# A perceiver block on one core: w_cv's product split over two PSUM banks, LN moments by the aggregating operation, and r's low part moved

### What does this kernel compute?

```python
x = x + xattn(layernorm(x), ctx, ctx)      # 16 heads, softmax over 1601 keys, then W_O
x = x + rwkv(layernorm(x))
x = x + ffn(layernorm(x))                  # relu squared, ternary weights and a low-rank part

# rwkv, for its input x
h = LN1(x); xxx = h + (h - before(h)) * ts
k, v, r = xxx @ Wk.T, xxx @ Wv.T, sigmoid(xxx @ Wr.T)
x = x + r * wkv(time_first, k, v)          # a scan over the tokens
h2 = LN2(x); xxx2 = h2 + (before2(h2) - h2) * ts
kc, rc = xxx2 @ Wck.T, sigmoid(xxx2 @ Wcr.T)
out = x + rc * (relu(kc) ** 2 @ Wcv.T)     # Wcv: 256 x 1024
```

### What does the change do?

w_cv's product is written to two banks, one for each token tile: tile 0 in the bank that it had, tile 1 in the bank whose uses before and after are `CK 3` and the next group's `O`. TensorE signals each tile by itself; VectorE makes the two residual operations and the statistics tile by tile, 256 columns each, in place of 512. The mean and variance come from one `bn_aggr` for each tile, in place of six small operations (seven in the first LN), in all three LNs. In each pair the low part of r's product goes behind the third LN's transposes.

```diff
--- before.py
+++ after.py
@@ -1028,14 +1028,14 @@
 TRING = 4
 
 TUSES = ([("O", 0), ("Z1", 0), ("X", 0), ("X", 1), ("X", 2), ("Y", 0), ("Z2", 0), ("CR", 0)]
-         + [("CK", i) for i in range(NHP)] + [("CV", 0), ("Z3", 0)]
+         + [("CK", i) for i in range(NHP)] + [("CV", 0), ("CV", 1), ("Z3", 0)]
          + [("FC", i) for i in range(NHP)] + [("FP", 0)])
 TKINDS = ["O", "Z1", "X", "Y", "Z2", "CR", "CK", "CV", "Z3", "FC", "FP"]
 TCOUNT = {k: sum(u[0] == k for u in TUSES) for k in TKINDS}
 
 
 TBANKS = {
-    3: [("O", 0), ("X", 1), ("CR", 0), ("CK", 3)],
+    3: [("O", 0), ("X", 1), ("CR", 0), ("CK", 3), ("CV", 1)],
     1: [("Z1", 0), ("Y", 0), ("CK", 1), ("Z3", 0), ("FC", 2)],
     2: [("X", 0), ("Z2", 0), ("CK", 2), ("FC", 0), ("FC", 3)],
     0: [("X", 2), ("CK", 0), ("CV", 0), ("FC", 1), ("FP", 0)],
@@ -1080,7 +1080,7 @@
 
         x1, y, z, y2, xy, x2, res = (both(n, [P, GTT, D]) for n in ("x1", "y", "z", "y2", "xy", "x2", "res"))
         stats = both("tstats", [P, GTT, 6])
-        mv = both("tmv", [P, 7, GTT])
+        mv = both("tmv", [P, GTT, 2])
         veps = both("tveps", [P, GTT])
         rstd = both("trstd", [P, GTT])
         rn = both("rn", [P, 4, GTT])
@@ -1128,7 +1128,7 @@
             sems(n) for n in ("ln_stat", "ln_aggr", "ln_eps", "ln_rstd", "ln_out"))
         shifted, mixed, wkv, exps, squared, summed, stored = (
             sems(n) for n in ("shifted", "mixed", "wkv", "exps", "squared", "xy_in", "stored"))
-        NLN, NWKV, NEXP, NAG = 3, 22, 4, 6
+        NLN, NWKV, NEXP = 3, 23, 4
 
         def bank(s, kind, j=0):
             return ps[TRING * s + tail_bank(kind, j)]
@@ -1199,7 +1199,7 @@
                     r = rn[s]
                     base = 4 * g
                     pool.wait_ge(ln_rstd[s], NLN * g + 1)
-                    pool.tensor_tensor(r[:, 0, :], mv[s][:, 6, :], rstd[s][:], ALU.mult).then_inc(again[s], 1)
+                    pool.tensor_tensor(r[:, 0, :], mv[s][:, :, 1], rstd[s][:], ALU.mult).then_inc(again[s], 1)
                     pool.wait_ge(again[s], base + 1)
                     pool.tensor_tensor(r[:, 1, :], r[:, 0, :], rstd[s][:], ALU.mult).then_inc(again[s], 1)
                     pool.wait_ge(again[s], base + 2)
@@ -1383,33 +1383,27 @@
                     dve.wait_ge(full[s][kind], TCOUNT[kind] * g + j + 1)
                     return bank(s, kind, j)
 
+                def statistics(s, n, src):
+                    dve.bn_stats(stats[s][:, n, :], src[:, n, :]).then_inc(ln_stat[s], 1)
+
+                def aggregated(s, g, k):
+
+                    dve.wait_ge(ln_stat[s], (NLN * g + k + 1) * GTT)
+                    for n in range(GTT):
+                        dve.bn_aggr(mv[s][:, n, :], stats[s][:, n, :]).then_inc(ln_aggr[s], 1)
+                    dve.wait_ge(ln_aggr[s], (NLN * g + k + 1) * GTT)
+                    dve.tensor_scalar(veps[s][:], mv[s][:, :, 1], EPS, None, ALU.add).then_inc(ln_eps[s], 1)
+
                 def deviation(s, g, k, src):
-
-                    m = mv[s]
                     for n in range(GTT):
-                        dve.bn_stats(stats[s][:, n, :], src[:, n, :]).then_inc(ln_stat[s], 1)
-                    dve.wait_ge(ln_stat[s], (NLN * g + k + 1) * GTT)
-
-                    even, odd = stats[s][:, :, 1:3], stats[s][:, :, 4:6]
-                    dve.tensor_tensor(m[:, 0, :], even[:, :, 0], odd[:, :, 0], ALU.add).then_inc(ln_aggr[s], 1)
-                    dve.tensor_tensor(m[:, 1, :], even[:, :, 0], odd[:, :, 0], ALU.subtract).then_inc(ln_aggr[s], 1)
-                    dve.tensor_tensor(m[:, 2, :], even[:, :, 1], odd[:, :, 1], ALU.add).then_inc(ln_aggr[s], 1)
-                    dve.wait_ge(ln_aggr[s], (NLN * g + k) * NAG + 3)
-                    dve.tensor_scalar(m[:, 3, :], m[:, 0, :], 0.5, None, ALU.mult).then_inc(ln_aggr[s], 1)
-                    dve.tensor_tensor(m[:, 4, :], m[:, 1, :], m[:, 1, :], ALU.mult).then_inc(ln_aggr[s], 1)
-                    dve.wait_ge(ln_aggr[s], (NLN * g + k) * NAG + 5)
-                    dve.scalar_tensor_tensor(m[:, 5, :], m[:, 4, :], D / 4.0, m[:, 2, :],
-                                             ALU.mult, ALU.add).then_inc(ln_aggr[s], 1)
-                    dve.wait_ge(ln_aggr[s], (NLN * g + k) * NAG + 6)
-                    if k == 0:
-                        dve.tensor_scalar(m[:, 6, :], m[:, 5, :], 1.0 / D, None, ALU.mult).then_inc(y_out[s], 1)
-                    dve.tensor_scalar(veps[s][:], m[:, 5, :], 1.0 / D, EPS, ALU.mult, ALU.add).then_inc(ln_eps[s], 1)
+                        statistics(s, n, src)
+                    aggregated(s, g, k)
 
                 def scaled(s, g, k, src, dst, done):
 
                     dve.wait_ge(ln_rstd[s], NLN * g + k + 1)
                     for n in range(GTT):
-                        dve.tensor_scalar(dst[:, n, :], src[:, n, :], mv[s][:, 3, n:n + 1], rstd[s][:, n:n + 1],
+                        dve.tensor_scalar(dst[:, n, :], src[:, n, :], mv[s][:, n, 0:1], rstd[s][:, n:n + 1],
                                           ALU.subtract, ALU.mult).then_inc(done, 1)
 
                 def enter(s, g):
@@ -1426,7 +1420,7 @@
 
                 def enter_end(s, g, after):
 
-                    dve.wait_ge(y_out[s], 3 * g + 3)
+                    dve.wait_ge(y_out[s], GTT * g + GTT)
                     if after:
                         dve.wait_ge(full[s]["Z3"], g)
                     dve.wait_ge(again[s], 4 * g + 4)
@@ -1551,13 +1545,18 @@
                 def channel_out(s, g):
 
                     dve.wait_ge(free[s]["CR"], g + 1)
-                    dve.scalar_tensor_tensor(crs[s], cr[s], 1.0, in_two(take(s, g, "CV")),
-                                             ALU.add, ALU.mult).then_inc(free[s]["CV"], 1)
-                    dve.wait_ge(free[s]["CV"], g + 1)
-                    dve.wait_ge(summed[s], g + 1)
-                    dve.scalar_tensor_tensor(x2[s][:], crs[s], 0.5, xy[s][:], ALU.mult, ALU.add).then_inc(wkv[s], 1)
-                    did(s, g, 22)
-                    deviation(s, g, 2, x2[s])
+                    for n in range(GTT):
+                        b = take(s, g, "CV", n)
+                        dve.scalar_tensor_tensor(crs[s][:, n, :], cr[s][:, n, :], 1.0, b[:, D * n:D * n + D],
+                                                 ALU.add, ALU.mult).then_inc(free[s]["CV"], 1)
+                        dve.wait_ge(free[s]["CV"], GTT * g + n + 1)
+                        if n == 0:
+                            dve.wait_ge(summed[s], g + 1)
+                        dve.scalar_tensor_tensor(x2[s][:, n, :], crs[s][:, n, :], 0.5, xy[s][:, n, :],
+                                                 ALU.mult, ALU.add).then_inc(wkv[s], 1)
+                        did(s, g, 22 + n)
+                        statistics(s, n, x2[s])
+                    aggregated(s, g, 2)
 
                 def channel_end(s, g):
                     scaled(s, g, 2, x2[s], z[s], ln_out[s])
@@ -1746,9 +1745,15 @@
                     pe.wait_ge(x_low[s], 2 * g + 1)
                     low_by_channels(s, g, "X", 0, kvr(0), 0)
 
+                def values_high(s, g, m):
+                    high_by_channels(s, g, "X", m, kvr(m), 0)
+
+                def values_low(s, g, m):
+                    low_by_channels(s, g, "X", m, kvr(m), 0)
+
                 def values(s, g, m):
-                    high_by_channels(s, g, "X", m, kvr(m), 0)
-                    low_by_channels(s, g, "X", m, kvr(m), 0)
+                    values_high(s, g, m)
+                    values_low(s, g, m)
 
                 def turn_back(s, g):
                     pe.wait_ge(wkv[s], NWKV * g + 21)
@@ -1778,8 +1783,9 @@
 
                 def channel_values(s, g, between=lambda: None):
 
-                    b = give(s, g, "CV")
+
                     for n in range(GTT):
+                        b = give(s, g, "CV", n)
                         for c in range(NHC):
                             if n == 0 and c % 2 == 0:
                                 pe.wait_ge(squared[s], 2 * NHP * g + c // 2 + 1)
@@ -1787,7 +1793,7 @@
                                              start=(c == 0), stop=(c == NHC - 1))
                             if n == 0 and c == 1:
                                 between()
-                    last.then_inc(full[s]["CV"], 1)
+                        last.then_inc(full[s]["CV"], 1)
 
                 def feed_in(s, g):
 
@@ -1883,8 +1889,9 @@
                     values(x, gx, 1)
                     if more:
                         project(y, gy + 1)
-                    values(x, gx, 2)
+                    values_high(x, gx, 2)
                     turn(y, gy, "Z3", NLN * gy + 3)
+                    values_low(x, gx, 2)
                     feed_in(y, gy)
                     feed_more(y, gy, 2)
                     turn_back(x, gx)
```

### What did one profiled run look like?

The page is one execution under the profiler, slowest core; times in us unless marked ns, Lnnn a source line. Parts: engine busy times, 40 slices in busy tenths (PEclk is TensorE's granted clock), DMA queues, the critical chain, the costliest instruction groups (busy, mean ns, idle before and its releaser), DMA issues. The chain is left out here.

```text
span 1565.2 us, 54993 instructions
## 1 busy us (share of the span) xinstructions
PE 1486.2 (95%) x23996; PEld 1113.9 (71%) x23996; DVE 1076.4 (69%) x2198; ACT 989.3 (63%) x1741; POOL 284.3 (18%) x229
## 2 busy tenths in 40 slices
PE   5989999999999999999999999999999769999997
PEld 3557777777777777777777777777767548778876
DVE  5476666666666666666666666666688877777761
ACT  3446666677666666666767766666665555656552
POOL 4341111222111111111122211111110101111100
PEclk9999999999999999999999999999999979999999
DMA  6454444444445444444444444444434100000000
GB/s 205 129 144 110 115 123 117 124 119 121 114 115 147 112 110 110 110 120 118 122 120 118 121 116 113 138 122 110 102 79 104 63 1 8 8 8 8 8 8 14
DMA packets 84254, 150.74 MB, mean 96 GB/s; under 512 B 41744, under 2 KB 50208, under 8 KB 84016
## 3 DMA queue, kind: packets, MB, share of 16 engines
q1 hardware_dynamic: 82896, 146.65, 35.3%
q10 hardware_dynamic: 1120, 0.59, 0.1%
HBM read 64.29 MB, written 4.19 MB: 44 GB/s over the span
## 5 line engine op out<-in xcount | busy, mean ns | idle before, releaser
L774 DVE TENSOR_REDUCE mx<-ring 128x1 f32<-128x512 f32 x768 | 493.1, 685 | 168.8 <-PE ring L933 167.1
L738 ACT ACTIVATE PR<-sc 128x512 f32<-128x512 f32 (+1 forms) x832 | 451.4, 597 | 156.6 <-PE sc L961 148.4
L183 DVE SCALAR_TENSOR_TENSOR Kl<-ring,bk_c,Kh 128x512 f16<-128x512 f32 x240 | 152.1, 635 | 171.3 <-ACT Kh L178 170.9
L961 PEld LDWEIGHTS sc<-QS,KS 128*128 128x128 f16 (+1 forms) x3328 | 216.2, 99 | 73.3 <-ACT PR L738 2.4
L961 PE MATMUL sc<-QS,KS 128*128 128x128 f16 (+1 forms) x3328 | 255.6, 220 | 2.4 <-ACT PR L738 1.5
L933 PE MATMUL ring<-KS,QS 96*128 96x512 f16 x768 | 235.4, 382 | 2.9 <-DVE mx L774 2.7
L977 PE MATMUL out_ps<-PR,V 128*32 128x64 f32 x13312 | 233.2, 221 | 1.1 <-ACT PR L738 1.1
L178 ACT ACTIVATE Kh<-ring,bk_c 128x512 f16<-128x512 f32 x240 | 139.7, 595 | 132.7 <-PE ring L156 132.7
L977 PEld LDWEIGHTS out_ps<-PR,V 128*32 128x32 f32 x13312 | 196.7, 110 | 36.9 <-issue 23.0
L675 POOL TENSOR_TENSOR split<-ctx_w,split 128x1024 f16<-128x1024 f32 (+1 forms) x60 | 102.7, 1712 | 423.6 <-ACT split L701 412.2
L190 ACT COPY V<-ring 128x512 f32<-128x512 f32 (+1 forms) x217 | 120.5, 555 | 89.5 <-PE ring L171 89.5
(11 more groups left out here) (237 smaller groups left out, 2064.7 us busy)
## 6 DMA issues: line engine op xcount, KB each, us to landing
ctx_w<-in_ctx_T SPq DMA_DIRECT2D x32, 1601.0 KB, 7.7
KS<-Kh SPq DMA_DIRECT2D x512, 100.1 KB, 2.5
KS<-Kl SPq DMA_DIRECT2D x256, 100.1 KB, 2.6
QS<-q_rows SPq DMA_DIRECT2D x192, 16.0 KB, 1.9
xN<-in_x SPq DMA_DIRECT2D x4, 512.0 KB, 10.6
out_dram<-res SPq DMA_DIRECT2D x8, 256.0 KB, 2.1
q_rows<-qh SPq DMA_DIRECT2D x2, 512.0 KB, 2.6
q_rows<-ql SPq DMA_DIRECT2D x2, 512.0 KB, 3.1
```

The lines of the kernel that those rows point to most:

```text
L183: return dve.scalar_tensor_tensor(Kl[:, o, w], bank[:, 0:GW[g]], bk_c[:, o:o + 1], Kh[:, o, w], ALU.add, ALU.subtract)
L738: act.activation(PR[p_buf(b, t)][0:m, 512 * (j % 2):512 * (j % 2) + 512], sc[j % SC][0:m, :], ACT.Exp).then_inc(exped, 1)
L774: dve.tensor_reduce(mx[:, p, g:g + 1], bank[:, :], AX.X, ALU.max).then_inc(out_ring["B"], 1)
L961: last = pe.matmul(sc[j % SC][0:r, P * i:P * i + P], KS[b.par][:, p, P * t:P * t + r], QS[b.n % 3][:, p, :], start=True, stop=True)
```

### How long did it take before?

| | us |
|---|---|
| median of 3 runs (lowest to highest) | 1566.08 (1565.59 to 1567.38) |
| the profiled execution | 1567.07 |
| its span in the trace | 1565.2 |
| TensorE busy over the span | 1486.2 (95%) |
| VectorE busy over the span | 1076.4 (69%) |
| ScalarE busy over the span | 989.3 (63%) |
| GpSimd busy over the span | 284.3 (18%) |

### What did the forecast say?

It took TensorE to set the tail's time. Pairs +3.6 and +0.1, first group -1.1, last group -1.3 and pairs' starts -0.2 were summed to +1.1 us; it predicted 1566.9 us, range 1562.8 to 1570.0.

### What happened to the run time?

Change in run time: -0.26%.

| | before | after |
|---|---|---|
| median of 12 runs, us (lowest to highest) | 1567.87 (1565.46 to 1570.12) | 1562.82 (1561.06 to 1565.19) |
| ratio to the kernel before, 95% interval | | 0.9974 (0.9966 to 0.9982) |
| the profiled execution, us | 1567.07 | 1562.78 |
| its span, us | 1565.2 | 1561.0 |

The kernel became 0.26% faster (about 4.1 us by the ratio, 5.05 by the medians), and the interval excludes 1. The prediction had +1.1 us and "within 0.2%".

The account below looks back on a forecast made before the run.

Parts of the forecast that it names:

- +1.1 us: Whole kernel: the sum of the predicted losses in the pairs and savings elsewhere, a slightly longer time.
- within 0.2%: Whole kernel: the outcome held likeliest, 0.68, against 0.16 each for faster or slower by over 0.2%.
- the pairs' other LNs: At the pairs' starts: shorter LN moments were to give perhaps -0.2 us.
- the prediction's list of the idle times: TensorE in a pair: idles only 0.71 us for the third LN's z and 0.68 us for its fp16 copy.
- +0.6 us at the third LN: W_O waits for tile 1's bank, delaying entry sum and z: +0.6 us in each of six pairs, +0.1 in the seventh.
- 0.5 us for a dependent step of 256 columns: VectorE in a pair: about 0.5 us against 0.72, so residual and statistics grow by 0.6 us.
- r's low part: Third LN in a pair: it fills the 0.68 us wait for the fp16 copy, but the transposes then wait longer.
- -1.3 us: Last group, w_cv's end to z: tile 0 done early and shorter moments save 1.3 us.
- -1.1 us: First group: it alone has two LNs on the path, saving 0.6 and 0.5 us.
- a clock that stays up in the last group: After the last idle, cut to 3.7 us, TensorE might keep its clock, saving 2.2 us more; four chances in ten.

### Why was the prediction wrong?

**The main cause.** The kernel became 0.26% faster (ratio 0.9974, 0.9966 to 0.9982) because the mean and variance of each LN (its moments) take about 0.5 us less, and most of that gain was spent again on the split of w_cv's product. With the aggregating operation alone the kernel took 0.9948 of the time before (0.9931 to 0.9965), twice the whole change's gain; with the two banks and the work by tile alone it took 1.0023 (1.0013 to 1.0033). In the tail's steady part, a period (from one pair to the next) is 35.74 us before, 34.77 with the moments alone, 36.12 with the tiles alone and 35.61 with both. The two do not add up: -0.97 and +0.38 would be -0.59 us, and both together gave -0.12. What is lost is the third LN's own saving of 0.5 us. With the tiles, the normalised rows that TensorE transposes there (z) stand behind VectorE's entry sum, which waits for the W_O product, and a run of the whole change with the third LN's moments left as they were had a period only 0.06 us longer.

**The step that failed: the pairs' other LNs.** The forecast was 1566.9 us, slightly above the time before; the kernel took 1562.8. The prediction charged a pair +0.6 us and gave the shorter moments of the first and second LN "perhaps -0.2" us for all pairs together, with no row behind it. It took TensorE to wait for z in one place of a pair, at the third LN. But there is a second, at the transposes inside the ffn's last product: from the half of that product ahead of them to the half behind them it was 4.78 us before and is 4.33 after, 0.45 us less in each of six pairs, 2.7 us in all. VectorE does the moments of the first and the second LN right ahead of that z, so both savings (0.6 and 0.5 us) come together there. The profile before had told it: in each of the six pairs four weight loads of these transposes waited 0.42 or 0.43 us for the first LN's z, and the next four 0.22 or 0.23 us for the second LN's. The row of the eight matmuls beside them has no bracket, and the prediction's list of the idle times has neither wait. A run of the whole change with only the third LN's moments left as they were keeps this gain (4.33 us).

**The step that was right but too large: +0.6 us at the third LN.** The mechanism was as predicted: tile 1 lies in the bank that the next group's W_O product needs, so this product waits for VectorE (0.65 us, 0.74 in the last of the six pairs), VectorE's entry sum waits for it (0.68, 0.74 in the last), and z begins 0.33 us (0.40) later than before, counted from the first residual operation. The stretch around it grew by 0.32 us (0.37) and not by 0.6. The prediction took 0.5 us for a dependent step of 256 columns; measured starts are 0.45 us apart (1469.12, 1469.57, 1470.03), and the residual operations and statistics grew by 0.38 us and not by 0.6. With tile 1 in a bank that is free earlier, the period fell from 35.61 to 35.15 us and the kernel took 0.9953 of the time before (0.9937 to 0.9968): the choice of bank alone costs 0.46 us in a pair, nearly half of what the moments give. The rest of the loss, 35.15 against 34.77, is the work by tile: two residual operations and the statistics take 2.61 us in tiles and 2.23 whole, the same 0.38 us.

**r's low part.** r's product has a part with the high and one with the low fp16 half of its input. The prediction said that the low part, put behind the transposes, fills the wait for the fp16 copy and that the wait for z grows by as much. Both are in the traces: the copy's wait fell from 0.68 to 0.24 us, and TensorE idles 0.56 us for z; with the low part put back the copy's wait is 0.68 us again and the row of z's transposes has no idle bracket. The tail then took 326.4 us against 326.3, so its place is worth nothing while z comes late.

**The last group and the head.** Predicted were -1.3 us from the end of w_cv's product to z in the last group; measured -1.46 (the lag between the two traces grows from 1.78 us at the w_cv product to 3.24 at the transposes). Predicted for the head were -1.1 us, from two LNs of the first group; the trace shows -1.04 up to the first matmuls of the first pair. Then it loses 0.6, because TensorE's clock was at its lower level for more of the pair's first matmuls (the second eight took 1.91 us in place of 1.65, the four after them 1.02 in place of 0.60), so the head ended 0.40 us shorter.

**The clock.** Four chances in ten were given to a clock that stays up in the last group. In part it did: the transposes took 0.66 us in place of 1.12, but the 16 matmuls behind them still took 3.23 (3.60 before). What the prediction did not see is that the pair before it would lose its clock: there TensorE idled 2.73 us where it had idled 2.44, the granted clock was then 0.50 from 1510 to 1512 us, 1.2 GHz, and the 16 matmuls took 3.19 us in place of 1.92. The lag of 2.44 us that the change had gained by then fell to 1.17.

**The sum.** Put with measured sizes: -0.4 head, -0.74 in the six periods (+0.32 and -0.45 in each of five, +0.37 and -0.45 in the sixth), -1.9 in the last pair and group: -3.0 us, where the trace's tail has 329.34 against 326.32. The prediction's terms add up to +1.1 us; its 1566.9 lies only 0.8 above the 1566.08 measured by then, and nothing in it says what makes up the difference. Of the 4.1 us between +1.1 and -3.0, about 2.5 are the pairs' other LNs and 1.6 the third LN; the head gave 0.7 less than its term, and the last pair and group 0.7 more. The other 1.2 us between the two spans came before the tail, in code that did not change, and the tail's start moves by 2 us between traces of kernels that are alike up to there; no cause in the change was found for it.

### What carries over to other kernels?

A row of several instructions in a timeline can hold a wait inside: compare its length with that of the same instructions elsewhere (eight transposes in 1.30 us here, 1.04 when nothing held them) before calling the engine busy, and look at the weight loads' rows beside it. When a result moves to another buffer, look at who uses that buffer next and what waits behind that user: here the bank chosen cost 0.46 us in a pair, and with another of the same four no product waited. Two changes that go in together can have opposite signs; each was worth measuring alone, since the better half by itself made the kernel 0.52% faster, where both together made it 0.26% faster.

### What did the runs show of the hardware that was not expected?

Two aggregating operations on 128x6 statistics take 0.25 us together, and from their start to the end of the variance it is 0.45 us (1471.73 to 1472.18), where six small operations on 128x2 took 0.96 (1473.59 to 1474.55). Cutting a 512-column step of 0.69 us into 256-column ones of 0.41 to 0.43 us makes a dependent chain longer: two residual operations and the statistics took 2.23 us whole and 2.61 in tiles.

How long TensorE idled does not by itself tell whether its clock fell. Ahead of the third LN's transposes in the last pair the idle time was 1.92 us (moments alone) and 2.44 (before), after which 16 matmuls took 1.92 us; with 2.31 (low part ahead), 2.73 (whole change) and 2.83 us (tiles alone) they took 3.15, 3.19 and 3.60. With 2.75 (tile 1 in another bank) and 3.26 us (third LN's moments as before) the transposes themselves were already slow, 1.11 us in place of 0.66, and the 16 matmuls took 2.59 and 2.51. So 2.31 us cost the clock and 2.44 did not. What else decides was not settled, and it moves single stages by 1 to 2 us between kernels whose code is the same there: the head took 49.23 us with the whole change and 51.56 with the moments alone, where the granted clock was 0.50 from 1240 to 1248 us (0.54 and 0.60 in the two halves of that stretch with the whole change).
